# A fused recurrent kernel: router power in two halves, scan inputs around the o gate, first gate tiles at the end of their step, a copy moved within ScalarE's step

### What does this kernel compute?

```python
x = x + L0(x, cond)          # Haar transform with a gate: here x1 = x * (2 + gate)
x = x + L1(x, cond)          # shared gated MLP plus 2 of 8 experts, chosen per token:
                             #   s = sigmoid(concat(x, cond) @ router_W)
                             #   the top two of s + bias, weights s / sum(s)
x = x + L2(x, cond)          # LSTM over time:
def step(carry, xw_t):
    A = xw_t + prev_h @ Wh                  # gates i, f, o, g
    next_c = f * prev_c + i * g
    next_h = o * tanh(next_c)
x = x + L3(cond, x)          # leaky recurrence over time:
def step(h, z_t):
    gate = sigmoid(h @ Wh.T + z_t @ Wz.T + b)
    h_new = tanh(h * leak + gate * z_t)
```

### Which lines change?

The router's power, one GpSimd instruction over 128x8, becomes two over 128x4, the first one step earlier (v = -11, then v = -10), and its reader waits for both. The scan's input products, once in 8 steps, are done for one half of the outputs before the o tiles and for the other half, together with the scan's low-weight products, after them. In step 20 of a chunk (step 4 of the next one) its four gate tiles come behind the MLP pieces instead of ahead of them. Three matmuls of `up` leave step 4, as many come to step 1, and steps 2 and 3 keep their number. ScalarE's copy of z's high part moves from before the i, f, g activation to behind it.

```diff
@@ -48,10 +48,10 @@
     -14: [("router",)],
     -1: [("up", 0, 0, 0)],
     0: [("up", 0, 0, 1), ("up", 0, 1), ("up", 0, 2), ("up", 0, 3)],
-    1: [("up", 1, 0)],
-    2: [("up", 1, 1)],
-    3: [("up", 1, 2), ("up", 1, 3), ("up", 2, 0), ("up", 2, 1, 0)],
-    4: [("up", 2, 1, 1), ("down", 0, 0)],
+    1: [("up", 1, 0), ("up", 1, 1, 0)],
+    2: [("up", 1, 1, 1), ("up", 1, 2, 0)],
+    3: [("up", 1, 2, 1), ("up", 1, 3), ("up", 2, 0), ("up", 2, 1)],
+    4: [("down", 0, 0)],
     5: [("down", 0, 1), ("up", 3, 0)],
     6: [("up", 3, 1), ("down", 1, 0), ("down", 1, 1)],
     7: [("down", 2, 0), ("down", 2, 1), ("up", 4, 0)],
@@ -72,7 +72,7 @@
 for j in range(8):
     PIECES[23 + j] = [("gate", 1, j)]
 
-ORDER = {"gate": 0, "up": 1, "down": 2, "turn": 3, "router": 4}
+ORDER = {"gate": 0, "up": 1, "down": 2, "first gate": 3, "turn": 4, "router": 5}
 
 UP_END = {0: 0, 1: 3, 2: 4, 3: 6, 4: 8, 5: 9, 6: 11, 7: 12, 8: 13, 9: 15}
 
@@ -83,7 +83,7 @@
 SUM_LATE_AT = {1: 7, 7: 15}
 HID_LO_EARLY_AT = {0: 4, 1: 6}
 HID_LO_LATE_AT = {2: 6, 3: 8, 4: 9, 5: 10, 6: 12, 7: 13, 8: 14, 9: 16}
-X1_AT, X1_SPLIT_AT, LOGITS_AT, POW_AT, ROUTING_AT = -19, -15, -13, -10, -9
+X1_AT, X1_SPLIT_AT, LOGITS_AT, POW_AT, ROUTING_AT = -19, -15, -13, (-11, -10), -9
 X2_AT, X2_LOW_AT = 19, (19, 20)
 Z_AFTER, SCAN_INPUTS_AFTER, Y_AFTER = PART, LAG, LAG + PART + 3
 BEGIN, END = base(0) + X1_AT, T - PART + Y_AFTER
@@ -426,10 +426,12 @@
                     pool.tensor_tensor(y[:, p % 2].rearrange("p k t b -> p k (t b)"), z_of[p % 2],
                                        s_hist[:, p % 2].rearrange("p k t b -> p k (t b)"), ALU.add).then_inc(y_ready, 1)
                 for c, v in live(s):
-                    if v == POW_AT:
-                        pool.wait_ge(logits_ready, c + 1)
-                        pool.tensor_tensor(exp_neg[:, :], euler[:, :], neg_logits[:, :], ALU.pow)\
-                            .then_inc(exp_ready, 1)
+                    for n in range(2):
+                        if v == POW_AT[n]:
+                            experts = slice(E // 2 * n, E // 2 * (n + 1))
+                            pool.wait_ge(logits_ready, c + 1)
+                            pool.tensor_tensor(exp_neg[:, experts], euler[:, experts], neg_logits[:, experts],
+                                               ALU.pow).then_inc(exp_ready, 1)
                 if scan == -1:
                     add_leaked(0)
                 if 0 <= scan < T - 1:
@@ -491,11 +493,6 @@
                 next_state(scan - 1)
                 split_high(s)
                 gelu(s, 1)
-                p = part_at(s, Z_AFTER)
-                if p is not None:
-                    wait(act, scan_in_done, p)
-                    act.wait_ge(z_ready, p + 1)
-                    act.activation(z_p[0][:, :, :], z_of[p % 2], ACT.Copy).then_inc(z_high, 1)
                 for c, v in live(s):
                     if v == X1_SPLIT_AT:
                         act.wait_ge(x1_ready, c + 1)
@@ -516,6 +513,11 @@
                     act.wait_ge(ig_summed, s + 1)
                     act.activation(now[:, 0:3 * HB], gate_sums[:, s % 2, 0:3 * HB], ACT.Tanh, scale=0.5 / SCALE)\
                        .then_inc(igf_act, 1)
+                p = part_at(s, Z_AFTER)
+                if p is not None:
+                    wait(act, scan_in_done, p)
+                    act.wait_ge(z_ready, p + 1)
+                    act.activation(z_p[0][:, :, :], z_of[p % 2], ACT.Copy).then_inc(z_high, 1)
                 if 0 <= s < T:
                     act.wait_ge(o_summed, s + 1)
                     act.activation(now[:, 4 * HB:5 * HB], gate_sums[:, s % 2, 3 * HB:4 * HB], ACT.Tanh,
@@ -584,7 +586,7 @@
                     dve.wait_ge(route, ROUTE * c + n)
 
                 if u == 0:
-                    dve.wait_ge(exp_ready, c + 1)
+                    dve.wait_ge(exp_ready, 2 * (c + 1))
                     dve.tensor_scalar(exp_plus[:, :], exp_neg[:, :], 1.0, None, ALU.add).then_inc(route, 1)
                 if u == 1:
                     after(1)
@@ -847,17 +849,18 @@
                 if half == 1 and n == len(TILES) - 1:
                     ins.then_inc(inputs_done, 1)
 
-            def scan_inputs(p):
-                if p == 0:
-                    pe.wait_ge(w_low, len(SPLITS))
-                pe.wait_ge(z_split, p + 1)
-                wait(pe, s_summed, PART * p)
-                for o in range(KD):
-                    add(scan_ps[:, 0, o, :], bias_parts[:, :], pick_tok[:, 4 * KD + o], start=(o == 0))
-                    for k in range(KD):
-                        ins = add_split(scan_ps[:, 0, o, :], [w[:, KD + k, P * o:P * (o + 1)] for w in leak_p],
-                                        [a[:, k] for a in z_p])
-                ins.then_inc(scan_in_done, 1)
+            def scan_inputs(p, o):
+                if o == 0:
+                    if p == 0:
+                        pe.wait_ge(w_low, len(SPLITS))
+                    pe.wait_ge(z_split, p + 1)
+                    wait(pe, s_summed, PART * p)
+                add(scan_ps[:, 0, o, :], bias_parts[:, :], pick_tok[:, 4 * KD + o], start=(o == 0))
+                for k in range(KD):
+                    ins = add_split(scan_ps[:, 0, o, :], [w[:, KD + k, P * o:P * (o + 1)] for w in leak_p],
+                                    [a[:, k] for a in z_p])
+                if o == KD - 1:
+                    ins.then_inc(scan_in_done, 1)
 
             def up(c, q, part, only=None):
                 ps = up_ps[q % 2]
@@ -919,7 +922,8 @@
                 ins.then_inc(router_done, 1)
 
             def fill_pieces(s):
-                pieces = [(ORDER[piece[0]], c, piece) for c, v in live(s) for piece in PIECES.get(v, [])]
+                pieces = [(ORDER["first gate" if v == 20 else piece[0]], c, piece)
+                          for c, v in live(s) for piece in PIECES.get(v, [])]
                 return sorted(pieces, key=lambda one: one[0])
 
             def fill(pieces):
@@ -964,16 +968,20 @@
                         ins = high_weights(ig_ps, j, IG_TILES[j])
                     ins.then_inc(ig_done, 1)
                 p = part_at(s, SCAN_INPUTS_AFTER)
-                if p is not None:
-                    scan_inputs(p)
-                if 0 <= scan < T:
-                    s_at = scan % PART * B
+
+                def scan_low():
                     pe.wait_ge(s_hi_ready, scan + 1)
                     for o in range(KD):
                         for k in range(KD):
                             add(scan_ps[:, 0, o, s_at:s_at + B], leak_p[1][:, k, P * o:P * (o + 1)],
                                 s_both[:, scan % 2, k, 0, :])
+
+                s_at = scan % PART * B
                 pieces = fill_pieces(s)
+                if p is not None:
+                    scan_inputs(p, 0)
+                elif 0 <= scan < T:
+                    scan_low()
                 if 0 <= s < T:
                     if p is None:
                         fill(pieces[:1])
@@ -984,6 +992,9 @@
                     for j in range(2, 4):
                         ins = high_weights(fo_ps, j, FO_TILES[j])
                     ins.then_inc(o_done, 1)
+                if p is not None:
+                    scan_inputs(p, 1)
+                    scan_low()
                 if 0 <= scan < T:
                     pe.wait_ge(s_lo_ready, scan + 1)
                     for o in range(KD):
```

### What does the profiler show before the change?

How to read it: one execution, slowest core, us unless ns; L and a number is a source line. 1 busy time by engine, 2 the same in 40 slices (tenths; PEclk the granted TensorE clock), 3 DMA queues, 4 the chain that set the end, 5 groups by cost and what they waited for, 6 DMA issues and landing times.

```text
span 1262.9 us, 78858 instructions
## 1 busy us (share of the span) xinstructions
PE 1192.3 (94%) x31764; PEld 1103.6 (87%) x31764; DVE 1105.0 (87%) x6769; ACT 758.5 (60%) x3844; POOL 512.1 (41%) x1813
## 2 busy tenths in 40 slices
PE   4799999999999999999999999999999999999963
PEld 4689999999999999999999999999999999999862
DVE  5889999999999999999999999999999999999763
ACT  3556666666666666666666666666666666666543
POOL 3114444443444444344444434444443444443333
PEclk8999999999999999999999999999999999999755
DMA  9000000000000000000000000000000000000000
GB/s 302 7 7 11 13 8 11 13 12 10 13 12 9 10 13 12 11 12 12 9 11 13 12 11 12 13 11 8 12 13 10 12 12 9 6 9 9 6 6 8
DMA packets 34622, 22.44 MB, mean 18 GB/s; under 512 B 19280, under 2 KB 33232, under 8 KB 34256
## 3 DMA queue, kind: packets, MB, share of 16 engines
q1 hardware_dynamic: 33024, 17.31, 4.9%
q10 hardware_dynamic: 1232, 0.10, 0.1%
HBM read 13.20 MB, written 4.19 MB: 14 GB/s over the span
## 4 chain that ended last, share of the span: by engine, by line
PE 60%; DVE 20%; POOL 8%; ACT 5%; issue 5%; DMA 1%; POOLq 0%; ACTq 0%; DVEq 0%
PE up_ps L826 14%; PE ig_ps L826 14%; PE fo_ps L826 14%; PE tok_ps L826 12%; PE scan_ps L826 7%; DVE gate_sums L750 5%; POOL exp_neg L431 3%; ACT cell_gates L521 2%; DVE parts L767 2%; DVE hid_hi L663 2%; DVE h L790 2%; DVE moe_sum L649 2%; DVE s_links L795 1%; DVE h_both L801 1%; ACT tanh_c L524 1%
## 5 line engine op out<-in xcount | busy, mean ns | idle before, releaser
L826 PE MATMUL fo_ps<-h_both,Wh_lo 128*128 128x8 f16 x4096 | 255.7, 168 | 20.7 <-DVE h_both L788 15.4
L826 PEld LDWEIGHTS fo_ps<-h_both,Wh_lo 128*128 128x128 f16 x4096 | 185.6, 97 | 83.0 <-DVE h_both L788 44.9
L438 POOL TENSOR_TENSOR s_both<-s_hist,s_both 128x16 f16<-128x16 f32 x511 | 111.5, 218 | 351.8 <-ACT s_hist L485 351.8
L826 PE MATMUL fo_ps<-h_both,Wh_hi 128*128 128x16 f16 x4096 | 250.7, 169 | 0.9
L750 DVE TENSOR_REDUCE gate_sums<-fo_ps 128x16 f32<-128x32 f32 x1024 | 192.3, 188 | 45.1 <-PE fo_ps L826 39.7
L521 ACT ACTIVATE cell_gates<-gate_sums 128x16 f32<-128x16 f32 x512 | 110.5, 216 | 195.7 <-DVE gate_sums L750 195.7
L517 ACT ACTIVATE cell_gates<-gate_sums 128x48 f32<-128x48 f32 x512 | 124.4, 243 | 147.0 <-DVE gate_sums L750 146.5
L826 PE MATMUL up_ps<-x_hi,W1e_hi 128*128 128x128 f16 x1024 | 193.2, 219 | 3.6 <-DVE hid_hi L663 3.1
L826 PE MATMUL up_ps<-x_lo,W1e_hi 128*128 128x128 f16 x1024 | 193.5, 219 | 0.0
L826 PE MATMUL up_ps<-x_hi,W1e_lo 128*128 128x128 f16 x1024 | 193.3, 219 | 0.0
L484 ACT ACTIVATE s_both<-s_links 128x16 f16<-128x16 f32 x511 | 117.4, 230 | 104.2 <-DVE s_links L795 94.4
(11 more groups left out here) (164 smaller groups left out, 4549.0 us busy)
## 6 DMA issues: line engine op xcount, KB each, us to landing
x_in<-x_dram SPq DMA_DIRECT2D x32, 128.0 KB, 3.2
out_dram<-y SPq DMA_DIRECT2D x64, 64.0 KB, 2.0
W1e_sb<-W1e_dram SPq DMA_DIRECT2D x4, 512.0 KB, 9.2
W2e_sb<-W2e_dram SPq DMA_DIRECT2D x4, 512.0 KB, 8.8
w_sb<-w_dram SPq DMA_DIRECT2D x3, 512.0 KB, 8.4
Wx_sb<-Wx_dram SPq DMA_DIRECT2D x1, 1024.0 KB, 9.9
Wh_sb<-Wh_dram SPq DMA_DIRECT2D x1, 1024.0 KB, 11.1
gateW<-L_W_dram SPq DMA_DIRECT2D x2, 256.0 KB, 3.5
```

What stands on the lines that cost most here:

```text
L438: pool.tensor_tensor(s_both[:, (scan + 1) % 2, :, 1, :], was, s_both[:, (scan + 1) % 2, :, 0, :], ALU.subtract)\
L826: return mm(to, w, a, start=start, stop=True, skip_group_check=True)
```

### What were the times without the change?

| what | value |
|---|---|
| time, median of 3 (range) | 1266.42 us (1265.16 to 1266.99) |
| the profiled execution: time, span | 1264.71 us, 1262.9 us |
| busy: PE, PE weight loads, DVE, ACT, POOL | 94%, 87%, 87%, 60%, 41% |
| chain that ended last: PE, DVE, POOL, ACT, issue | 60%, 20%, 8%, 5%, 5% |
| step 1 of a chunk, 597.63 to 599.88 us | PE idle from about 599.64 to 599.88 |
| step 4, 604.44 to 606.98 us | 2.54 us |
| step 5, 606.98 to 609.25 us | 2.27 us |
| step 6, 609.25 to 611.49 us | 2.24 us |
| step 7, 611.49 to 614.01 us | 2.52 us |
| matmuls of 128 columns start after one another | 0.055 us (598.35, 598.40, 598.46, ...) |

### Did it help?

The kernel now needs 0.83% more time.

The changed kernel takes 1276.44 us (median of 4 runs, 1275.74 to 1278.07) beside 1266.30 us of the kernel before (4 runs): 10.1 us or 0.8% slower, ratio 1.0083 with a 95% interval of 1.0065 to 1.0100. Its profiled execution took 1277.10 us with a span of 1275.3 us.

What follows compares the result with a forecast made beforehand. It took TensorE's in-order queue, 94% busy, to set the time. +0.85 - 0.31 - 0.33 = +0.21 us a chunk, about +6 us over some 30 chunks, with -1 us for scan inputs and copy, made 1271 us, between 1261 and 1281.

Steps and rivals of the forecast that it cites:

- a half power takes 0.85 us: Step 5, GpSimd, behind y and ahead of `s_both`: the first half takes 0.85 us; TensorE stands about as long in step 6.
- The second half hurts no more: Second half of the power: it no longer delays TensorE, as all behind it has already moved.
- the wait of 0.31 us in step 7: Step 7: the whole power holds back the scan state's low part, losing TensorE 0.31 us per chunk, which the change removes.
- step 4 wins 0.33 us: Step 4: 0.33 us a chunk taken of 0.37, from the gate tile's 0.20 wait and 0.17 of matmuls moved to step 1.
- the divided scan inputs and the moved copy of z: Split scan inputs and later copy of z's high part: together given -1 us over the kernel.
- The way to the other side: Those two reorderings each shorten steps by 0.1 us twice a chunk: 12 us won, about 1260 us; faster by over 0.2%: 0.27.
- The other danger named: GpSimd: a half power costs nearly a whole one, adding over 20 us; slower in general was given 0.61.

### Why was the prediction right, and where its sizes were off?

The steps here are the 16 LSTM steps of a chunk, of which the kernel has 32. The prediction said slower, 1271 us in a range of 1261 to 1281, and the kernel took 1276.44 us: 10.1 us more than before where 5 were forecast. The main cause is the one it named. GpSimd's queue is in order; in step 5 it does the output addition y and then the low part of the scan state, which TensorE's scan products of step 6 wait for. The first half of the power was put between the two. TensorE, whose matmuls also run in order and which has no gap left in that step, then stood for 1.06 us in the chunk read closely; its idle time until that low part was 25.4 us over the kernel, in 28 waits, where it had been 4.6 us. With the halves alone added to the kernel before, it took 21.0 us more (1285.89 beside 1264.88 us); with the whole power put back into the changed kernel, it took 21.4 us less (1255.05 us); with the same two halves in steps 6 and 8, where no other long operation of GpSimd stands ahead of that low part, and with the routing behind them two steps later, it took 1246.50 us. So neither the split nor the reorderings cost the time, but the place.

Step by step:

- Forecast: a half power takes 0.85 us, and TensorE stands as long in step 6. Right in mechanism, too small in size: a half takes 1.017 us where the whole takes 1.643, and TensorE stood for 1.06. This is the term that was mis-sized: 0.2 us a chunk, about 6 us in all. The estimate took nearly all of the time as going with the elements; if the time is a fixed part and a part for each element, the two sizes measured put about 0.39 us down to the instruction itself (2 x 1.017 - 1.643) and 0.16 us to each of its elements a partition.
- Forecast: the second half hurts no more, and the wait of 0.31 us in step 7, which the whole power had caused, goes. Right: with the change, step 7 took 2.23 us in the place of 2.52. Net, the halves cost 1.06 - 0.31 = 0.75 us a chunk; the mean over the chunks, with the halves alone put in or taken out, is 0.74.
- Forecast: step 4 wins 0.33 us, of a stall of 0.20 before the first gate tile and 0.17 of matmuls moved to an idle stretch in step 1. The gain is there, but somewhat smaller: with that part alone the kernel was 7.2 us faster (1257.70 us), 0.21 us a chunk in the mean. In one chunk step 4 went from 2.54 to 2.25 us and step 5 from 2.27 to 2.30, so a little of it was given back one step later, and 0.26 us were left.
- Forecast: the divided scan inputs and the moved copy of z together give 1 us. They gave between 1.4 and 2.7 us; neither was run without the other. The way to the other side that was named, 12 us from these two, did not come: step 10 became 0.07 us shorter and step 11 as much longer.
- The other danger named was a half power that costs nearly a whole one. It costs 62% of one, so this was partly so.

By the measured parts (the halves, the work of step 4, the scan inputs with the copy) the sum is +21.0 - 7.2 - 2.65 = +11.2 us beside a measured 10.1 with an interval of about 8 to 13. Two sizes were off in the same direction, the half power by 6 us and the gain of step 4 by 2 or 3, and the scan inputs a little the other way. The direction was earned, since the price and the two gains all came where they were forecast; the loss forecast was half of the one measured, and the width of the range covered that.

The Trainium skill, "TensorE: Matmul & The Clock Gate", in the table at its head, says that TensorE can draw weight loads ahead of matmuls in flight while GpSimd's queue is strictly first in, first out. The traces agree on GpSimd: the low part of the scan state (`s_both`), whose input was done at 616.25, began at 617.61, behind the half power that ran from 616.62. On TensorE they show loads drawn ahead, but none past a wait. These are its weight loads (PEld) in the changed kernel:

```profile
616.70 0.17 PEld L828 LDWEIGHTS fo_ps<-h_both,Wh_hi 128*128 128x128 f16 x4
617.87 0.17 PEld L828 LDWEIGHTS scan_ps<-s_both,leakW_hi 128*128 128x128 f16 x4 [1.00 <-POOL s_both L440]
617.97 0.10 PEld L828 LDWEIGHTS up_ps<-x_hi,W1e_hi 128*128 128x128 f16 x1
```

The loads begun at 616.70 ran while the products begun at 616.62 were in flight. But no load and no matmul passed the wait, which stands ahead of them in the program: the weights of the held scan products and of the MLP piece behind them, which do not depend on the scan state, were loaded from 617.87 and 617.97.

The page "GPSIMD Engine Reference" of the Trainium skill, section "Instruction dispatch", says that GpSimd calls a software routine for each instruction, at a cost of tens of cycles. Such a cost for each instruction is of the kind seen here, but at the 1.2 GHz that the same page gives in its section "Specifications", tens of cycles would be an estimated 0.1 us or less, and 0.39 us were measured for the power; no run here shows what the rest of it is.

### What carries over to other kernels?

An instruction on an in-order queue is priced by what stands behind it and when another engine needs that, and not by its length alone: the same two 1.02 us halves cost 21 us beside the whole power in one place and, a step or two later (with the routing two steps later too), won 8.5 us over it. Before splitting a long helper instruction, look for gaps of its engine that begin right after the last value that somebody waits for, and see whether a piece fits between it and the next one; in a step where the engine already has a second job ahead of such a value there is no gap. And when a change bundles several parts, the total can hide a good one: here reorderings that won 10 us were covered up by one placement that cost 21 us.

### What did the runs show of the hardware?

GpSimd's power does not take half the time for half the elements at this size: 128x8 took 1.643 us, 128x4 1.017 us (medians), so two halves are 0.39 us dearer than one whole. The distances from its start to the next instruction's say nearly the same, 1.62 us in the kernel before (611.02 to 612.64) and 0.99 us after (616.62 to 617.61). A subtraction over 128x16 (`s_both`) takes 0.22 us on the same engine and an addition (`s_add`) 0.25 us, so even 0.39 us is more than a whole simple instruction costs.

The clock was not part of it: the mean granted clock was 0.969 of 2.4 GHz in the changed kernel and 0.966 before, and 1.00 in both from 550 to 700 us, where the chunks shown lie, while the mean lengths of the steps that the change does not touch (12 to 15 of a chunk) agree between the two to within 0.003 us.
